# Where the second layer's score mask is added in a four-layer graph kernel: on TensorE or on VectorE

## The chip, the cores and the metric

One core of one Trainium2 chip runs the whole program. The metric is the device time of one execution in microseconds (us). The kernel before was timed three times: 1544.18, 1546.06 and 1546.88 us, median 1546.06.

## What is computed

128 independent graphs of 64 nodes, 256 features each, pass through four graph layers. Each layer is followed by a residual addition and a layer norm. Layer 0 is a graph attention with 4 heads, a second attention and a feed-forward block. Layer 1, the one that the change touches, is a dense attention with 8 heads of 32 features:

```
q, k, v = h @ Wq.T + bq, h @ Wk.T + bk, h @ Wv.T + bv          # split into 8 heads
scores  = einsum('bhqd,bhkd->bhqk', q, k) / sqrt(32)
scores  = where(adj == 0, -inf, scores)
out     = softmax(scores) @ v ;  out @ Wo.T + bo
```

Layer 2 is a sum over neighbours with a weight, layer 3 a small attention with one head.

## The kernel before, in words

The 8192 rows are cut into 32 groups of 256 rows (4 graphs), two tiles of 128 partitions (`T` = 2). Each group passes four stages, A (the heads of layer 0), B (the rest of layer 0), C (layer 1, `dots`) and D (layers 2 and 3, `last`). `pipeline` (line 59) runs them staggered: while group g is in stage A, group g-1 is in B, g-2 in C and g-3 in D. After three opening rounds comes a loop of 28 full rounds, and four shorter rounds end the program. Inside a round every engine takes the steps of the four stages in a fixed sequence, the strings in `ORDER` (line 37): each letter runs that stage's generator on that engine up to its next `yield`. An engine waits in order, so a step whose input is late holds up whatever stands behind it on that engine. SyncE's queue of DMAs has such a string as well (X loads the next group).

The eight banks of PSUM are four rings of two, one for each stage. A bank is taken (`acquire`), filled by TensorE, read by ScalarE or VectorE and released; `evacuated` waits for that release.

Stage C of a round, in the kernel before. On TensorE: the transposes of x1 (line 1214), k, q and v (`mm3`, lines 1068 to 1070), then the scores in two passes, q = 0 and q = 1 (line 1247). Each pass begins with two matmuls of an identity with the mask (line 1251; 256 columns, one for each bank) that open the accumulation, and 32 small matmuls (line 1262) on 32-row tiles of the array that add the products of q and k. The second pass first waits for `s_half`, the end of the first. Each pass is a step of its own, so other stages' steps can stand between them. VectorE then takes the row maximum of each bank (line 980, two of 128x512), subtracts it on the way from the bank to the buffer `sc` (line 985, two), and releases the bank. ScalarE takes the exponential of the whole buffer (line 733, 128x1024), VectorE sums it (line 864), scales the sum and inverts it (lines 868, 871), and GpSimd multiplies (line 555). TensorE transposes the probabilities (line 1275), multiplies them with v (line 1291; line 1283 is a matmul of 4 columns that goes ahead of it) and projects (`mm3`).

Neighbours that the argument needs. Stage A on TensorE: dots for the logits (line 1091), mask and logits (lines 1098, 1100), transposed probabilities (line 1109), the attention in two halves, c0 and c1 (line 1125), the weights of the four heads (`mm3`). Half c1 needs the banks of c0 back: ScalarE copies them (line 638), VectorE takes the remainder (line 899). The softmax of stage A goes over ScalarE (lines 620, 626), VectorE (885, 889, 892) and GpSimd (515). Stage B: two halves of two output tiles (lines 1068 to 1070, w_out), attention (1178), feed-forward (`mm3`, w_ffn, its first product waiting for GpSimd's line 535, the second for 538), then VectorE's y0 (line 945), moments (837, 840, 842), the norm (851), two GpSimd passes (541, 546), moments and the norm again, which yields x1. Stage D: transposes of x2 (1214), two products (w_msg), the adjacency (1319), transposes of x3, h3 (1329), a small attention (1348), and the output.

`norm_apply` (line 851) is used for x1, x2, x3 and the output; `cols_low` (line 965) makes the low part of a transposed x.

Of the kernel before, what the change touches and what calls it, by code (L numbers as in the profile page):

```python
# [5 lines left out]
F32 = mybir.dt.float32  # L6
F32R = mybir.dt.float32r
# [6 lines left out]
P = 128  # L14
# [20 lines left out]


ORDER = {
    "pe": "BABBDBCDADCBCCDACACBDADBCADAAADCCDBBAACAACBC",
    "act": "DABCBABDCAACBCBADAADAABACDBADBDCDBDACACABBCAAACDAABCB",
    "dve": "DCAADADBBDDBDBDAACCCCAACCBCBDDDAADAAAADADACBBBCBCCCBBDB",  # L40
    "pool": "ABCBADCBABDAAABBC",
    "sp": "XBBCDXD",
}


# [87 lines left out]
def build_program(nc, io):  # L133
    groups = io["x"].shape[0] // G
    with ExitStack() as ctx:  # L135
# [20 lines left out]
        eye2 = sb("eye2", [P, NODES], F32)  # L156
        same = sb("same_graph", [P, P], F32R)
        mask0 = sb("mask0", [P, NODES], F32R)
        mask1 = sb("mask1", [P, NODES], F32R)
        ident32 = sb("ident32", [P, P], F32)  # L160
        adj_t = sb("adj_t", [P, P], F32R)
        deg = sb("deg", [P, 1], F32)
# [201 lines left out]
        v_swapped = sem("v_swapped")  # L364
        s_half = sem("s_half")
        s_exp = sem("s_exp")
        s_prob = sem("s_prob")
        o_hi = sem("o_hi")

# [207 lines left out]
        def _(act):  # L577
# [138 lines left out]
            def dots(g, first=False):  # L716

                cols(RC, g, 0, xt1, xt1_hi)
                yield
                for u, dst, bias in ((1, k32, bkc), (2, q32, bqc)):  # L720
                    RC.arrived(act, g, u)
                    for c in range(C):
                        last = sc_.activation(dst[:, c, :], RC.bank(u)[:, c * G:(c + 1) * G], ACT.Identity,
                                              bias=bias[:, c:c + 1])
                    RC.release(last, u)
                    yield
                RC.arrived(act, g, 3)
                RC.release(sc_.activation(v32[:, :, :], RC.bank(3).rearrange("p (t n) -> p t n", t=T), ACT.Copy), 3)
                yield

                for b in range(2):
                    RC.evacuated(act, g, 4 + b)
                sc_.activation(sc, sc, ACT.Exp, scale=DH ** -0.5).then_inc(s_exp, 1)
                yield
                yield
                for t in range(T):
                    RC.arrived(act, g, 6 + t)
                    RC.release(sc_.activation(pt1[:, t, :], RC.bank(6 + t), ACT.Copy), 6 + t)
                    yield
                yield  # L740

                for c in range(C):
                    RC.arrived(act, g, 8 + c)
                    sc_.activation(o1[0][:, c, :], RC.bank(8 + c)[:, 0:G], ACT.Identity, bias=bvc[:, c:c + 1]).then_inc(o_hi, 1)
                yield
                inverse_std(g + 1, mv1, rs1, var1_ready, safe1, rstd1_ready)
# [33 lines left out]
        def _(dve):  # L780
# [47 lines left out]

            ch_a = Chain(dve, a_chain, 4)
            ch_b = Chain(dve, b_chain, 10)  # L830
            ch_c = Chain(dve, c_chain, 8)
            ch_d = Chain(dve, d_chain, 8)

            def moments(ch, src, st, mv, held, done):
# [133 lines left out]
            def dots(g, first=False):  # L968
# [8 lines left out]
                    RD.arrived(dve, g - 1, 0)  # L977
                for b in range(2):
                    RC.arrived(dve, g, 4 + b)
                    ch.add(ve.tensor_reduce(smax[:, 0, 8 * b:8 * b + 8], RC.bank(4 + b).rearrange("p (m n) -> p m n", n=NODES),  # L980
                                            AX_X, ALU.max))
                    yield
                ch.wait()
                for b in range(2):
                    RC.release(ve.tensor_tensor(sc[:, 8 * b:8 * b + 8, :], RC.bank(4 + b).rearrange("p (m n) -> p m n", n=NODES),
                                               bc(col(smax[:, 0, 8 * b:8 * b + 8]), [P, 8, NODES]), ALU.subtract), 4 + b)
                    yield
                dve.wait_ge(s_exp, g + 1)
                yield from inverse_sum(ch, sc, sden[:, 0, :], ok=True, last=s_sum_ready)
                yield  # L990
# [72 lines left out]
        def _(pe):  # L1063
# [162 lines left out]
            def dots(g, first=False):  # L1226
# [17 lines left out]
                    RC.evacuated(pe, g, u)  # L1244
                for b in range(2):
                    RC.acquire(pe, g, 4 + b)
                for q in range(2):
                    if q == 1:
                        pe.wait_ge(s_half, 2 * g + 2)
                    for b in range(2):  # L1250
                        te.matmul(RC.bank(4 + b)[:, q * G:q * G + G].rearrange("p (m n) -> p m n", n=NODES), ident[:, :],
                                  bc(mask1[:, :].rearrange("p (a n) -> p a n", a=1), [P, T * C, NODES]), start=True, stop=False)
                    for t in range(T):
                        for c in range(C):
                            at_ = ((q * T + t) * C + c) * NODES
                            for s in range(2):
                                half = slice(s * NODES, s * NODES + NODES)
                                mine = slice(t * P + s * NODES, t * P + s * NODES + NODES)
                                for b in range(2):
                                    part = slice(32 * (2 * q + b), 32 * (2 * q + b) + 32)  # L1260
                                    done = t == T - 1 and c == C - 1
                                    last = te.matmul(RC.bank(4 + b)[half, at_:at_ + NODES], q32[part, c, mine], k32[part, c, mine],
                                                     start=False, stop=done)
                                    if done and s == 1 and q == 0:
                                        last.then_inc(s_half, 1)
                                    elif done and s == 1:
                                        RC.filled(last, 4 + b)
# [120 lines left out]
```

## Time and profile before

| | |
|---|---|
| median of three runs | 1546.06 us |
| the profiled execution, its reported time | 1546.16 us |
| its span, first to last instruction | 1544.4 us |
| mean granted TensorE clock over the span | 0.970 of full speed |
| TensorE busy | 1309.9 us (85%) |
| VectorE busy | 1033.8 us (67%) |
| ScalarE busy | 889.7 us (58%) |
| GpSimd busy | 630.1 us (41%) |

The profiled execution reported 1.8 us more than its span. Matmuls are pipelined, so a matmul's duration in the trace is its passage and not its price: the price is the distance to the next start. Weight loads (PEld) stand one to a matmul, and their starts show the issue.

### The profile page before, as it was taken

The numbers are of one execution on the slowest core, as the hardware profiler recorded it, in microseconds if no ns is written. First come the engines' busy times: TensorE is split into PE (matmuls) and PEld (weight loads), VectorE is DVE, ScalarE is ACT, GpSimd is POOL, SyncE is SP. The second block draws the span as 40 slices with busy tenths as digits, with TensorE's granted clock in tenths as the row PEclk, the third lists the DMA queues.
The fourth block names the chain that finished last, engine by engine and source line by source line (L and its number), as shares of the span: only waits on it lengthen the run. The fifth ranks groups of instructions, "written<-read, shape, count | busy, mean of one in ns | idle before, by whom it ended". The sixth has DMA issues, their size and how long they took to land. (4 is left out here: it accounts for less than half of the span.)

```text
span 1544.4 us, 40213 instructions
## 1 busy us (share of the span) xinstructions
PE 1309.9 (85%) x14176; PEld 1185.5 (77%) x14176; DVE 1033.8 (67%) x2588; ACT 889.7 (58%) x2794; POOL 630.1 (41%) x571
## 2 busy tenths in 40 slices
PE   0168999999999999999999999999999999999864
PEld 0057888888888888888888888888888888888763
DVE  4224677767776777776776777776777677777553
ACT  1234566666666666666666656666666666666421
POOL 2023444444445444444444544444344544444320
PEclk9998999999999999999999999999999999999875
DMA  4211110111111110111101111011111111010000
GB/s 114 81 31 32 36 42 21 42 42 42 36 34 42 39 42 25 36 42 42 42 27 42 39 42 36 25 42 42 42 34 36 42 39 42 19 42 24 24 13 16
DMA packets 68958, 59.33 MB, mean 38 GB/s; under 512 B 6625, under 2 KB 68513, under 8 KB 68801
## 3 DMA queue, kind: packets, MB, share of 16 engines
q1 hardware_dynamic: 68432, 58.22, 12.8%
q0 software_dynamic: 496, 0.73, 0.3%
q8 instruction: 18, 0.29, 0.1%
q14 instruction: 12, 0.09, 0.0%
HBM read 40.05 MB, written 8.39 MB: 31 GB/s over the span
## 5 line engine op out<-in xcount | busy, mean ns | idle before, releaser
L520 POOL TENSOR_TENSOR heads_lo<-work,heads_hi 128x512 fp32r<-128x512 f32 x128 | 164.3, 1294 | 122.7 <-ACT heads_hi L661 122.6
L667 ACT ACTIVATE work<-work,eps 128x2 f32<-128x2 f32 x160 | 47.3, 296 | 253.5 <-DVE work L842 253.5
L851 DVE TENSOR_SCALAR work<-work 128x256 f32<-128x256 f32 x320 | 144.2, 496 | 43.3 <-ACT work L669 40.7
L1068 PE MATMUL psum<-share,w_heads_hi 128*128 128x256 f32 x512 | 155.5, 304 | 15.3 <-DVE share L899 15.2
L906 DVE TENSOR_SCALAR work<-work 128x512 f32<-128x512 f32 x128 | 99.5, 777 | 80.5 <-ACT work L652 80.4
L1068 PE MATMUL psum<-w_out_hi,heads_hi 128*128 128x258 f32 x512 | 150.8, 294 | 0.1
L1070 PE MATMUL psum<-share,w_heads_lo 128*128 128x256 f32 x512 | 146.3, 286 | 0.0
L1069 PE MATMUL psum<-share,w_heads_hi 128*128 128x256 f32 x512 | 146.2, 285 | 0.0
L1069 PE MATMUL psum<-w_out_lo,heads_hi 128*128 128x258 f32 x512 | 144.7, 283 | 0.0
L1070 PE MATMUL psum<-w_out_hi,heads_lo 128*128 128x258 f32 x512 | 144.3, 282 | 0.0
L567 POOL TENSOR_TENSOR diag<-work,eye 128x128 f32<-128x128 f32 x32 | 12.8, 400 | 319.1 <-ACT work L765 319.1
L837 DVE BATCH_NORM_STATS2 work<-work 128x6 f32<-128x256 f32 x320 | 119.9, 416 | 10.8 <-POOL work L571 5.6
L1068 PEld LDWEIGHTS psum<-share,w_heads_hi 128*128 128x128 f32 x512 | 99.5, 194 | 22.7 <-DVE share L899 18.9
L1069 PEld LDWEIGHTS psum<-share,w_heads_hi 128*128 128x128 f32 x512 | 99.6, 195 | 0.0
L1070 PEld LDWEIGHTS psum<-share,w_heads_lo 128*128 128x128 f32 x512 | 99.1, 194 | 0.0
L652 ACT ACTIVATE work<-psum 128x512 f32<-128x512 f32 x128 | 77.0, 602 | 36.5 <-PE psum L1070 36.5
L638 ACT ACTIVATE share<-psum 128x512 fp32r<-128x512 f32 x128 | 73.1, 598 | 42.8 <-PE psum L1125 42.7
L885 DVE SCALAR_TENSOR_TENSOR work<-psum,work 128x512 f32<-128x512 f32 x32 | 22.1, 692 | 112.6 <-ACT work L620 112.6
L1069 PEld LDWEIGHTS psum<-w_out_lo,heads_hi 128*128 128x128 f32 x512 | 97.3, 190 | 0.0
L1068 PEld LDWEIGHTS psum<-w_out_hi,heads_hi 128*128 128x128 f32 x512 | 96.7, 189 | 0.5 <-POOL heads_lo L520 0.5
L1070 PEld LDWEIGHTS psum<-w_out_hi,heads_lo 128*128 128x128 f32 x512 | 96.9, 189 | 0.0
L1125 PE MATMUL psum<-pt,work 64*128 64x128 f32 x512 | 78.0, 292 | 19.9 <-DVE share L899 11.9
(217 smaller groups left out, 4840.7 us busy)
## 6 DMA issues: line engine op xcount, KB each, us to landing
work<-x_dram SPq DMA_DIRECT2D x64, 256.0 KB, 2.9
work<-xT_dram SPq DMA_DIRECT2D x32, 256.0 KB, 3.2
x_swapped<-x_dram SPq DMA_DIRECT2D x64, 128.0 KB, 3.1
out_dram<-work SPq DMA_DIRECT2D x32, 256.0 KB, 2.2
wh_swapped<-wh SPq DMA_DIRECT2D x64, 64.0 KB, 2.6
v32x<-v SPq DMA_DIRECT2D x64, 64.0 KB, 2.1
h_swapped<-h SPq DMA_DIRECT2D x64, 32.0 KB, 1.9
work<-w_heads_dram SPq DMA_DIRECT2D x1, 1024.0 KB, 5.5
```

The lines of the kernel that those rows point to most:

```text
L520: po.tensor_tensor(ht[1][:, C * h:C * h + C, :], hf[h % 2], ht[0][:, C * h:C * h + C, :].bitcast(F32), ALU.subtract).then_inc(ht_lo, 1)
L638: sc_.activation(zt[0][:, c, :, :].rearrange("p (q e) n -> p q e n", e=2)[:, :, e, :], RA.bank(u).rearrange("p (q n) -> p q n", q=2), ACT. ...
L652: sc_.activation(ex[n % 2], RA.bank(7 + n).rearrange("p (c n) -> p c n", c=C), ACT.Exp).then_inc(ex_ready, 1)
L667: sc_.activation(rs[:, :, 0], mv[:, :, 1], ACT.Ln, bias=eps[:, 0:1]).then_inc(safe, 1)
L837: ch.add(ve.bn_stats(st[:, t, :], src[:, t, :]))
L851: add[t](ve.tensor_scalar(dst[:, t, :], src[:, t, :], mv[:, t, 0:1], rs[:, t, 0:1], ALU.subtract, ALU.mult))
L885: RA.release(ve.scalar_tensor_tensor(lg, RA.bank(1).rearrange("p (m n) -> p m n", n=NODES), SLOPE / (1.0 - SLOPE), lg, ALU.mult, ALU.add), 1)
L906: ch.add(ve.tensor_scalar(ex[n % 2], ex[n % 2], 1.0, -1.0, ALU.min, ALU.add))
L1068: te.matmul(out, lhs[0], rhs[0], start=start, stop=False)
L1069: te.matmul(out, lhs[0], rhs[1], start=False, stop=False)
L1070: return te.matmul(out, lhs[1], rhs[0], start=False, stop=stop)
L1125: last = te.matmul(o, rows_[half, t, c * P:c * P + P], pt0[half, t, :, s * NODES:(s + 1) * NODES], start=True, stop=True)
```

## The change

On TensorE, each pass's two mask matmuls go. Ahead of the passes stand two matmuls of 4 columns instead, one for each bank, and one ahead of the second pass; the score matmuls each write their own block with `start=True, stop=True`. On VectorE, the two operations that read a bank become additions of the mask into `sc`, and release the banks; then one maximum and one subtraction go over the whole buffer in place. ScalarE's exponential waits for a semaphore of that subtraction instead of for the banks. `mask1` becomes a plain float32 tile. All five order strings are replaced.

```diff
 ORDER = {
-    "pe": "BABBDBCDADCBCCDACACBDADBCADAAADCCDBBAACAACBC",
-    "act": "DABCBABDCAACBCBADAADAABACDBADBDCDBDACACABBCAAACDAABCB",
-    "dve": "DCAADADBBDDBDBDAACCCCAACCBCBDDDAADAAAADADACBBBCBCCCBBDB",
-    "pool": "ABCBADCBABDAAABBC",
-    "sp": "XBBCDXD",
+    "pe": "BABBBDCDADCCBDCACCABDDABDACAAACCDBBACACAABDC",
+    "act": "ADCBBABDCAACBCDABAADADDBAACCBBDABADCACABBDCAACAAABDCB",
+    "dve": "DCAADDADDDBBDBBCCAACCAACCCBBDDAADAAAACAABBBDBDCDCCBDCBB",
+    "pool": "ACBBADCBDABAAABBC",
+    "sp": "XBBXCDD",
 }
...
-                for b in range(2):
-                    RC.evacuated(act, g, 4 + b)
+                act.wait_ge(s_shifted, g + 1)
                 sc_.activation(sc, sc, ACT.Exp, scale=DH ** -0.5).then_inc(s_exp, 1)
...
                 for b in range(2):
                     RC.arrived(dve, g, 4 + b)
-                    ch.add(ve.tensor_reduce(smax[:, 0, 8 * b:8 * b + 8], RC.bank(4 + b).rearrange("p (m n) -> p m n", n=NODES),
-                                            AX_X, ALU.max))
-                    yield
+                    ins = ve.tensor_tensor(sc[:, 8 * b:8 * b + 8, :], RC.bank(4 + b).rearrange("p (m n) -> p m n", n=NODES),
+                                           bc(mask1[:, :].rearrange("p (a n) -> p a n", a=1), [P, 8, NODES]), ALU.add)
+                    RC.release(ins, 4 + b)
+                    yield
+                for b in range(2):
+                    RC.evacuated(dve, g, 4 + b)
+                ch.add(ve.tensor_reduce(smax[:, 0, :], sc, AX_X, ALU.max))
+                yield
                 ch.wait()
-                for b in range(2):
-                    RC.release(ve.tensor_tensor(sc[:, 8 * b:8 * b + 8, :], RC.bank(4 + b).rearrange("p (m n) -> p m n", n=NODES),
-                                               bc(col(smax[:, 0, 8 * b:8 * b + 8]), [P, 8, NODES]), ALU.subtract), 4 + b)
-                    yield
+                ve.tensor_tensor(sc, sc, bc(col(smax[:, 0, :]), [P, T * H1, NODES]), ALU.subtract).then_inc(s_shifted, 1)
+                yield
...
                 for b in range(2):
                     RC.acquire(pe, g, 4 + b)
+                for b in range(2):
+                    te.matmul(RC.bank(4 + b)[:, 0:4], ident[:, :], ident[:, 0:4], start=True, stop=True)
                 for q in range(2):
                     if q == 1:
                         pe.wait_ge(s_half, 2 * g + 2)
-                    for b in range(2):
-                        te.matmul(RC.bank(4 + b)[:, q * G:q * G + G].rearrange("p (m n) -> p m n", n=NODES), ident[:, :],
-                                  bc(mask1[:, :].rearrange("p (a n) -> p a n", a=1), [P, T * C, NODES]), start=True, stop=False)
+                        te.matmul(RC.bank(4)[:, G:G + 4], ident[:, :], ident[:, 0:4], start=True, stop=True)
...
-                                                     start=False, stop=done)
+                                                     start=True, stop=True)
```

What the new strings move in a round, read letter by letter. TensorE: the two score passes stand together, ahead of c0; h3 stands ahead of c1; the adjacency ahead of v; the small attention of stage D behind the second feed-forward product; x2's transposes behind stage B's last half, directly ahead of x1's. VectorE: y2 (line 1022) ahead of stage A's reciprocal (892); the norm that makes x3 earlier; the two additions ahead of c0's two remainders and maximum and subtraction behind them; the small attention's y3 (1048) and its moments behind y0's; the output's norm and x2's norm behind the second set of x1's moments (837) and ahead of their aggregation. ScalarE: the copy of stage A's probabilities (632) ahead of an exponential of stage B; h3's copies (762, 765) ahead of c1's (638). GpSimd: line 551 ahead of 527, 571 earlier. SyncE: the three loads of x and its swapped rows (440 to 442) ahead of the swap of v (457, 458).

## Rows read from the trace of the kernel before

**Rows 1.** The windows view over 28 rounds: stretch, length, busy PE PEld DVE ACT POOL, clock.
```profile
190.20:1399.30 1209.10, 1114.44 (x12407) 1011.89 (x12406) 879.39 (x2184) 767.13 (x2438) 543.29 (x476) 1.00 0.13 38
```
**Rows 2.** The waits view: total us, times, longest.
```profile
PEld psum L1319 <- issue: 45.7, 29, 1.6
```
**Rows 3.** Timeline of weight loads, one round of the loop: start, duration, [idle before].
```profile
714.50 0.49 PEld L1109 LDWEIGHTS psum<-ident,work 128*128 128x128 f32 x4
...
716.27 0.18 PEld L1125 LDWEIGHTS psum<-pt,work 64*128 64x128 f32 x1 [0.33 <-issue]
...
719.47 0.18 PEld L1125 LDWEIGHTS psum<-pt,work 64*128 64x128 f32 x1 [0.49 <-DVE share L899]
...
720.56 0.97 PEld L1329 LDWEIGHTS psum<-w_last,xt 128*128 128x128 f32 x8
...
729.01 0.19 PEld L1068 LDWEIGHTS psum<-att_hi,w_ffn_hi 128*128 128x128 f32 x1 [0.53 <-POOL att_lo L535]
```
**Rows 4.** Timeline of ScalarE, the same round of the loop.
```profile
717.46 1.08 ACT L638 ACTIVATE share<-psum 128x512 fp32r<-128x512 f32 x2 [0.18 <-PE psum L1125]
719.25 0.60 ACT L759 ACTIVATE xt<-psum 128x512 f32<-128x512 f32 x1 [0.70 <-PE psum L1214]
...
721.96 1.06 ACT L733 ACTIVATE work<-work 128x1024 f32<-128x1024 f32 x1
```
**Rows 5.** Timeline of GpSimd, the same round.
```profile
713.33 1.04 POOL L515 TENSOR_TENSOR work<-work 128x512 f32<-128x512 f32 x1 [1.85 <-DVE work L892]
...
725.11 1.90 POOL L555 TENSOR_TENSOR work<-work 128x1024 f32<-128x1024 f32 x1 [0.97 <-DVE work L871]
727.68 1.27 POOL L535 TENSOR_TENSOR att_lo<-work,att_hi 128x512 fp32r<-128x512 f32 x1 [0.66 <-ACT att_hi L696]
...
742.11 1.30 POOL L546 TENSOR_TENSOR work<-work 128x512 f32<-128x512 f32 x1
```
**Rows 6.** Timeline of VectorE, from line 993 to the end of the round.
```profile
736.68 0.86 DVE L993 SCALAR_TENSOR_TENSOR o_lo<-psum,bvc,o_hi 128x256 fp32r<-128x256 f32 x2
737.46 0.68 DVE L945 TENSOR_TENSOR work<-psum,b_bc 128x512 f32<-128x512 f32 x1
...
739.94 0.73 DVE L851 TENSOR_SCALAR work<-work 128x256 f32<-128x256 f32 x2
...
743.80 0.74 DVE L837 BATCH_NORM_STATS2 work<-work 128x6 f32<-128x256 f32 x2
...
744.80 1.49 DVE L851 TENSOR_SCALAR work<-work 128x256 f32<-128x256 f32 x4
746.31 0.69 DVE L965 TENSOR_TENSOR xt<-psum,xt 128x512 fp32r<-128x512 f32 x1
```
**Rows 7.** Timeline of weight loads, an ending round where the score passes stand together.
```profile
1446.59 0.56 PEld L1262 LDWEIGHTS psum<-k,q 32*64 32x64 f32 x32
1447.40 0.30 PEld L1251 LDWEIGHTS psum<-mask,ident 128*128 128x128 f32 x2 [0.25 <-PE psum L1262]
1447.83 0.56 PEld L1262 LDWEIGHTS psum<-k,q 32*64 32x64 f32 x32
```
**Rows 8.** The same view, the round of the loop: a four-column matmul's load ahead of tiles.
```profile
731.82 0.19 PEld L1283 LDWEIGHTS psum<-ident 128*128 128x128 f32 x1
732.04 0.10 PEld L1291 LDWEIGHTS psum<-pt,v 64*32 64x32 f32 x1
```
**Rows 9.** Timeline of VectorE, the middle of the same round.
```profile
719.33 1.27 DVE L980 TENSOR_REDUCE work<-psum 128x8 f32<-128x512 f32 x2
720.64 1.29 DVE L985 TENSOR_TENSOR work<-psum,work 128x512 f32<-128x512 f32 x2
...
723.05 1.22 DVE L864 TENSOR_REDUCE work<-work 128x16 f32<-128x1024 f32 x1
```
**Rows 10.** Timeline of VectorE: one operation at two lengths in one round.
```profile
728.30 0.93 DVE L906 TENSOR_SCALAR work<-work 128x512 f32<-128x512 f32 x1 [1.02 <-ACT work L652]
...
730.39 0.42 DVE L906 TENSOR_SCALAR work<-work 128x512 f32<-128x512 f32 x1
```

More of the change, by code:

```diff
@@ L158, in build_program @@
         mask0 = sb("mask0", [P, NODES], F32R)
-        mask1 = sb("mask1", [P, NODES], F32R)
+        mask1 = sb("mask1", [P, NODES], F32)
         ident32 = sb("ident32", [P, P], F32)
@@ L366, in build_program @@
         s_exp = sem("s_exp")
+        s_shifted = sem("s_shifted")
         s_prob = sem("s_prob")
@@ L830, in _ @@
             ch_b = Chain(dve, b_chain, 10)
-            ch_c = Chain(dve, c_chain, 8)
+            ch_c = Chain(dve, c_chain, 7)
             ch_d = Chain(dve, d_chain, 8)
```

## The prediction

> **What bounds the kernel now.** I read the windows view first, to see what a round costs, then the waits of the weight loads, then one round of the loop engine by engine.
>
> The loop's 28 rounds take 1209.10 us, so 43.18 us each, at full granted clock throughout; TensorE is busy 92% of that and VectorE 73% [rows 1]. This looks like a kernel bound by TensorE, but no weight is loaded in 7 us of each round (1209.10 less 1011.89, over 28), and the largest repeated wait is 1.6 us, 29 times, ahead of the adjacency product of stage D [rows 1, 2]. So a round is a ring of dependencies through all engines, with TensorE's work as its filling. Two waits look removable and are not independent: the adjacency waits for y2 (line 1022) on VectorE, and right behind it the transposes of line 1109 start at 714.50, 0.13 us after GpSimd's product of line 515 ended (713.33 + 1.04) [rows 3, 5]. Whatever TensorE saves ahead of 714.50 it would wait for there.
>
> The ring, as I read it from 714.50 on: probabilities of stage A (1109), half c0 (716.27), ScalarE's and VectorE's evacuation, half c1 (719.47), first feed-forward product (729.01, which waited for GpSimd's line 535) [rows 3]; then the second product, y0 (737.46), two norms with GpSimd between them, x1 (done at 744.80 + 1.49 = 746.29), the low part of x2's transposes (746.31) and, through stage D's products, the next round's softmax [rows 6]. At c0, c1, the feed-forward and the next product behind line 965 a result of another engine arrives last.
>
> **The change part by part.**
>
> TensorE's own work. The masks that open the second pass cost 0.43 us (1447.40 to 1447.83) [rows 7]; I take the same for the first pass. A four-column matmul ahead of a tiled stretch costs 0.22 us (731.82 to 732.04) [rows 8]; two loads in a row take 0.30 against 0.19 for one, 0.11 more [rows 7, 8], so 0.33. The first pass saves 0.10, the second 0.21: 0.31 us a round, 9 us over 28 rounds. That is the whole gain.
>
> VectorE's own work. Before: two maxima 1.27 and two subtractions 1.29, 2.56 us [rows 9]. After: two additions out of a bank, the form of line 985, 1.29; one maximum over 1024, the form of line 864, 1.22; one subtraction over 1024 inside the buffer, which no row shows. Its bounds are the 1.22 us of that same-sized reduction and the 1.90 us of GpSimd's product of the same operands [rows 5, 9]; I take 1.22, VectorE's own row. Sum 3.73, so 1.17 us more a round, from 73% to 75% of the old round. What hides it: between c0's remainders and c1's copies VectorE waits for ScalarE. By the walk below the subtraction ends some 0.5 us before ScalarE would reach the exponential; beyond that half microsecond each tenth falls on the ring.
>
> ScalarE's new wait for the subtraction: behind it stand the exponentials of stage B, stage D's logits, and the copy that line 535 waits for. By the same walk it ends in time.
>
> Now the ring in the new order, from the transposes of line 1109, which the softmax chain still sets.
>
> 1109 to c0: 1.77 us before [rows 3]. Both score passes now stand in between, and c0 no longer covers `s_half`. In an ending round where the passes adjoin, the first takes 0.81 us to the next load, with 0.25 of waiting, and a pass's loads last 0.56 [rows 7]. Sum: transposes 0.49 [rows 3], two dummies 0.33, first pass 0.81, dummy 0.22, second pass 0.56, some 0.06 of change-over: 2.47. Later by 0.70; line 632's copy, moved ahead of an exponential on ScalarE, is done well before.
>
> c0 to c1: 3.20 before [rows 3]. h3 now stands ahead of c1 and needs x3's copy, which ScalarE makes behind c0's two. From c0's first load to the first copy 1.19 (716.27 to 717.46), a second copy 0.48 later (1.08 for two of 0.60), x3's copy 0.48 after that, 0.60 long, 0.05 to TensorE; then h3, 0.97 plus 0.12: 3.89 [rows 3, 4]. Later by 0.69. The remainders of c0 are ready some 0.7 us earlier; that is what h3's place costs.
>
> c1 to the feed-forward: 9.54 before [rows 3]. Copies 1.19 + 1.08, exponential 1.06 less 0.1 overlap, sum 1.22, the two small operations that invert it 0.55 to 0.84 (the latter between 723.05 + 1.22 and 725.11 before, with another operation between; I take 0.55, as that one moves behind), product 1.90, line 535 1.27, gaps 0.15: 8.32 [rows 4, 5, 9]. Earlier by 1.22: logits of stage D and its small attention no longer stand there, nor do VectorE's subtractions ahead of c1's remainders. The three together: 14.51 before, 14.68 after, +0.17.
>
> Feed-forward to y0: 8.45 before [rows 3, 6]. The same products in nearly the same order; y0 started 0.78 us after o1's remainder (line 993), which stood right ahead of it and now comes ahead of stage A's last head: a gain between 0 and 0.78, of which I take 0.3, as the product had ended within it [rows 6].
>
> y0 to x1: 746.29 - 737.46 = 8.83 before [rows 6]. The stage D attention has moved behind the second product, so its y3 and moments now fall between y0 and x1. They fit under GpSimd's two passes. x1's second moments waited behind x2's norm until 743.80, although line 546 ended at 743.41 [rows 5, 6]: 0.3 comes back. But after these moments the new string puts the output's norm and x2's norm ahead of the aggregation. Four norms take 1.49 [rows 6]: x2's pair, 0.75, comes in; the output's pair, which ran under ScalarE's round trip for the deviation, leaves that trip uncovered, 0.71. So -0.3 + 1.46 = +1.16.
>
> x1 to the next product: VectorE's line 965 and its consumer, unchanged.
>
> A round: +0.17 - 0.3 + 1.16 = +1.03, so **+1.0**. TensorE then waits for x1's transposes and for line 965's part: the saved 0.31 and more is given back there. Over 28 rounds 28 us; the seven opening and ending rounds hold stage C a few times, each with 1.17 us more on VectorE's chain and fewer conflicts, 0 to 4 us, of which I take 1. The profiled execution reported 1546.16 us (1.8 beyond its span), level with the median 1546.06: 1546.2 + 29 = **1575 us**.
>
> Moves costed at nothing. SyncE's loads of x stand ahead of v's swap, so both swaps wait for c1's end and three issues; before, v was first used 12.6 us after c1 began (719.47 to 732.04) [rows 3, 8]; if that cover were gone, the two issues and the landing would fall on the ring. y2 ahead of stage A's reciprocal and the adjacency ahead of v remove the wait of 1.6 us at the adjacency, and the transposes of 1109 wait instead. GpSimd's line 551 fits into its idle time (45% busy) [rows 1].
>
> **A lock between two engines.** The same operation of VectorE takes 0.42 us alone and 0.93 us when it starts at 728.30, inside line 535's stay on GpSimd (727.68 to 728.95); it ends 0.28 after that [rows 5, 10]. The Trainium skill, SBUF — State Buffer, Who interferes with whom, also has a VectorE instruction with two SBUF inputs contend with a GpSimd instruction that reads SBUF, and lets the earlier one hold the ports. By that rule the new subtraction, unlike the old one out of a bank, could hold up stage D's diagonal (line 567), which by the walk has slack; the sum would stay 1575.
>
> **The rivals.**
>
> Faster: the shorter TensorE work comes through. The mechanism is the fill: where TensorE's issue, not a result, ends each stretch, 0.31 us a round leave the time, 1546 - 9 = 1537. For it speaks the 92% [rows 1] and that each order moves a wait away from its old place; against it the waits named above, and that the saving falls ahead of c0, which waited 0.33 us [rows 3]. It decides once x1 is ready 1.3 us earlier than by my walk, within some 8.7 us of y0 instead of 10.0.
>
> No change: the extra norm pair is taken up by slack that I missed, and the ring stays at 43.2: 1546.
>
> Worse: stage B's operation of line 932, now behind the reciprocal, starts just after GpSimd's 1.90 us product and is held until its end. Line 940, ScalarE's copy and line 535 follow late, by up to 1.6 us a round: 1575 + 45 = 1620. For it speaks the 0.93 row [rows 10]; against, that line 932 can start 0.1 us before the product does. By the Trainium skill's rule above the earlier start decides, which would mostly spare this case.
>
> **How the numbers follow.** 0.2% is 3 us, about what a measurement of this kernel can tell from no change. My forecast has 0.60, its own range 1555 to 1596 (+0.3 to +1.7 a round, for the subtraction at 1.90 and 0.2 on each step). Faster 0.23, no change 0.10, worse 0.07. The 80% range reaches from the fast rival, 1537, to 1596; beyond it lie the worse rival and the chance that a wait vanishes altogether. Faster 0.23, same 0.10, slower 0.67.
>
> **What would show it.** Right: rounds of about 44.2 us; c0 about 2.5 us after line 1109, c1 about 3.9 after c0; x1 some 10 us after y0; TensorE waiting for line 851 at the transposes and line 965 behind them, and for line 515, with no wait left at the adjacency. Wrong: a round under 43.2, x1 less than 9.3 us after y0, or an exponential that waits for the subtraction.

## The result, and the profile after

The changed kernel takes 1593.35 us (median of 4 runs, 1589.09 to 1595.52) against 1545.27 us for the kernel before beside it: ratio 1.0307, 95% interval 1.0283 to 1.0331. It is slower by 48 us. The forecast was slower, 1575 us, with a range up to 1596. The profiled execution took 1595.52 us, its span 1593.7.

The windows view of the kernel after: stretch, length, busy PE PEld DVE ACT POOL, granted clock, then DMA.

```profile
190.20:1399.30 1209.10, 1068.36 (x11937) 980.28 (x11938) 867.17 (x2107) 735.77 (x2349) 543.79 (x460) 0.99 0.13 37
551.20:598.20 47.00, 41.90 (x444) 38.36 (x443) 32.08 (x78) 27.32 (x89) 19.57 (x17) 0.93 0.12 35
731.60:776.10 44.50, 39.31 (x444) 36.09 (x444) 32.10 (x78) 27.26 (x89) 20.19 (x17) 1.00 0.13 37
...
560.00:566.80 6.80, 6.11 (x41) 5.26 (x39) 4.86 (x7) 2.44 (x6) 0.40 (x1) 0.50 0.00 0
```

A usual round lasts 44.50 us instead of 43.18 [rows 1], at full clock. Some rounds last 47.00 at a mean clock of 0.93: inside them the granted clock is 0.50, the level of 1.2 GHz instead of 2.4, for 6.8 us. In the same 1209.10 us TensorE is busy 46 us less than before: some 27 rounds fit where 28 did.

The waits of the weight loads in the kernel after: total us, times, longest.

```profile
PEld psum L1217 <- issue: 51.4, 28, 1.9
PEld psum L1332 <- ACT xt L759: 37.5, 32, 1.2
PEld psum L1112 <- issue: 37.0, 28, 1.3
PEld psum L1278 <- issue: 31.8, 28, 1.2
...
PEld psum L1322 <- issue: 2.8, 17, 0.2
```

The adjacency's wait of 1.6 us [rows 2] is gone (line 1322 is the old 1319). In its place TensorE waits ahead of the transposes of stage A's probabilities (line 1112, the old 1109), ahead of h3 (1332, the old 1329), ahead of the transposes of the second layer's probabilities (1278, the old 1275) and, longest, ahead of x1's transposes (1217, the old 1214): 28 to 32 times each. In the usual round above no weight is loaded in 44.50 - 36.09 = 8.41 us, against the 7 of the prediction. What TensorE saved, it waits for, and more.

One round of the kernel after, weight loads: start, duration, what, [idle before].

```profile
737.67 0.42 PEld L1112 LDWEIGHTS psum<-ident,work 128*128 128x128 f32 x4 [1.31 <-issue]
...
740.01 0.18 PEld L1128 LDWEIGHTS psum<-pt,work 64*128 64x128 f32 x1
...
742.83 0.97 PEld L1332 LDWEIGHTS psum<-w_last,xt 128*128 128x128 f32 x8 [1.20 <-ACT xt L759]
743.92 0.18 PEld L1128 LDWEIGHTS psum<-pt,work 64*128 64x128 f32 x1
...
752.29 0.19 PEld L1071 LDWEIGHTS psum<-att_hi,w_ffn_hi 128*128 128x128 f32 x1
```

From the transposes to c0 it is 740.01 - 737.67 = 2.34 us, from c0 to c1 743.92 - 740.01 = 3.91, from c1 to the feed-forward 752.29 - 743.92 = 8.37. Before it was 1.77, 3.20 and 9.54 [rows 3].

VectorE in the same round, from the two new additions to the sum, then from y0 to line 965.

```profile
740.37 1.28 DVE L980 TENSOR_TENSOR work<-psum,mask 128x512 f32<-128x512 f32 x2
...
743.05 1.21 DVE L986 TENSOR_REDUCE work<-work 128x16 f32<-128x1024 f32 x1
744.29 1.23 DVE L989 TENSOR_TENSOR work<-work 128x1024 f32<-128x1024 f32 x1
...
747.18 1.22 DVE L864 TENSOR_REDUCE work<-work 128x16 f32<-128x1024 f32 x1
...
760.36 0.69 DVE L945 TENSOR_TENSOR work<-psum,b_bc 128x512 f32<-128x512 f32 x1 [0.51 <-PE psum L1073]
...
767.02 1.37 DVE L851 TENSOR_SCALAR work<-work 128x256 f32<-128x256 f32 x4
...
769.28 1.58 DVE L851 TENSOR_SCALAR work<-work 128x256 f32<-128x256 f32 x2 [0.67 <-ACT work L670]
770.78 0.68 DVE L965 TENSOR_TENSOR xt<-psum,xt 128x512 fp32r<-128x512 f32 x1
```

Additions, maximum and subtraction take 1.28, 1.21 and 1.23, 3.72 us together. The last pair of norms, the one that makes x1, takes 1.58 us; a pair takes 0.73 at 739.94 [rows 6]. y0 to x1's end is 769.28 + 1.58 - 760.36 = 10.50, against 8.83.

GpSimd in the same round shows what holds that pair. Its first two rows, stage D's diagonal (line 568, the old 567) and the second layer's product (line 556, the old 555), are needed further down.

```profile
744.74 1.04 POOL L568 TENSOR_TENSOR diag<-work,eye 128x128 f32<-128x128 f32 x1 [7.18 <-ACT work L765]
749.04 1.96 POOL L556 TENSOR_TENSOR work<-work 128x1024 f32<-128x1024 f32 x1 [3.27 <-DVE work L871]
...
768.55 1.09 POOL L562 TENSOR_TENSOR work<-work,degb_bc 128x512 f32<-128x512 f32 x1 [2.23 <-DVE work L851]
769.66 1.04 POOL L511 TENSOR_TENSOR diag<-work,eye 128x512 f32<-128x512 f32 x1
```

The pair begins at 769.28 and ends at 770.86. Line 562 runs until 769.64, the diagonal (line 511) until 770.70: the pair's end comes 0.16 us after the diagonal's.

### The profile page after: what moved, and what is told of

Read it like the earlier page. It is cut to its first block and busy times, and to the rows that moved or that the text cites. A ratio compares the mean times of both kernels' runs of the same rounds, so it can differ in the third digit from the quotient of the medians.

```text
span 1593.7 us, 40205 instructions
## 1 busy us (share of the span) xinstructions
PE 1305.1 (82%) x14144; PEld 1193.0 (75%) x14144; DVE 1055.0 (66%) x2588; ACT 885.6 (56%) x2794; POOL 651.4 (41%) x571
## 5 line engine op out<-in xcount | busy, mean ns | idle before, releaser
L851 DVE TENSOR_SCALAR work<-work 128x256 f32<-128x256 f32 x320 | 139.7, 486 | 38.5 <-ACT work L670 37.2
L906 DVE TENSOR_SCALAR work<-work 128x512 f32<-128x512 f32 x128 | 79.0, 617 | 104.6 <-ACT work L653 103.6
L568 POOL TENSOR_TENSOR diag<-work,eye 128x128 f32<-128x128 f32 x32 | 29.4, 918 | 258.2 <-ACT work L765 258.2
L1217 PE MATMUL psum<-ident,work 128*128 128x128 f32 x384 | 63.5, 291 | 64.3 <-DVE work L851 64.3
L556 POOL TENSOR_TENSOR work<-work 128x1024 f32<-128x1024 f32 x32 | 62.8, 1963 | 118.2 <-DVE work L871 118.2
L639 ACT ACTIVATE share<-psum 128x512 fp32r<-128x512 f32 x128 | 69.5, 595 | 65.8 <-PE psum L1128 65.8
L899 DVE TENSOR_TENSOR share<-psum,share 128x512 fp32r<-128x512 f32 x128 | 82.5, 687 | 34.8 <-ACT share L639 34.8
L1217 PEld LDWEIGHTS psum<-ident,work 128*128 128x128 f32 x384 | 45.9, 147 | 73.3 <-issue 51.4
```

The costliest lines, as they stand in the source:

```text
L556: po.tensor_tensor(sc, sc, bc(col(sden[:, 0, :]), [P, T * H1, NODES]), ALU.mult).then_inc(s_prob, 1)
L639: sc_.activation(zt[0][:, c, :, :].rearrange("p (q e) n -> p q e n", e=2)[:, :, e, :], RA.bank(u).rearrange("p (q n) -> p q n", q=2), ACT. ...
L851: add[t](ve.tensor_scalar(dst[:, t, :], src[:, t, :], mv[:, t, 0:1], rs[:, t, 0:1], ALU.subtract, ALU.mult))
L899: RA.release(ve.tensor_tensor(low_, RA.bank(u).rearrange("p (q n) -> p q n", q=2), hi_.bitcast(F32), ALU.subtract), u)
L906: ch.add(ve.tensor_scalar(ex[n % 2], ex[n % 2], 1.0, -1.0, ALU.min, ALU.add))
L1217: last = te.transpose(ring.bank(u)[:, k:k + P], src[:, t, c * P:c * P + P], ident32[:, :])
```

## The experiments

All kernels are read with the same ruler: seven points of the ring in each round, by the timelines, medians over those of the 26 middle rounds that ran at full clock. Each point is a start, but for "x1", which is the end of the last norm ahead of line 965; that norm makes x1, except in e11, where it makes x2. "Mask" is stage A's mask (the load of line 1098 in the code before); the last column but one counts the full-clock rounds.

| kernel | round | 1109–c0 | c0–c1 | c1–ffn | ffn–y0 | y0–x1 | x1–mask | mask–1109 | full clock | median us |
|---|---|---|---|---|---|---|---|---|---|---|
| before | 43.18 | 1.77 | 3.20 | 9.54 | 8.45 | 8.83 | 2.17 | 9.21 | 26 | 1545.27 |
| after | 44.50 | 2.34 | 3.91 | 8.37 | 8.07 | 10.49 | 2.06 | 9.26 | 23 | 1593.35 |
| e1_old_order | 44.37 | 1.77 | 3.20 | 10.73 | 8.45 | 8.82 | 2.18 | 9.22 | 22 | 1586.65 |
| e2_old_mask | 44.80 | 2.69 | 3.91 | 8.36 | 8.08 | 10.48 | 2.05 | 9.23 | 20 | 1605.50 |
| e3_norms_behind | 43.88 | 2.34 | 3.91 | 8.36 | 8.08 | 9.77 | 2.20 | 9.23 | 10 | 1616.50 |
| e4_diag_later | 44.15 | 2.34 | 3.91 | 8.37 | 8.08 | 9.76 | 2.48 | 9.22 | 13 | 1614.74 |
| e5_fill | 44.45 | 2.34 | 3.92 | 8.36 | 8.08 | 10.50 | 2.06 | 9.19 | 26 | 1583.47 |
| e6_norms_fill | 43.83 | 2.34 | 3.91 | 8.37 | 8.08 | 9.79 | 2.22 | 9.14 | 26 | 1566.41 |
| e7_before_softmax_first | 43.80 | 1.79 | 3.18 | 9.56 | 8.45 | 8.84 | 1.30 | 10.67 | 26 | 1562.98 |
| e8_after_softmax_first | 44.18 | 2.34 | 3.92 | 8.36 | 8.08 | 9.78 | 1.03 | 10.67 | 6 | 1646.77 |
| e9_before_exp_first | 44.04 | 2.25 | 3.61 | 9.54 | 8.45 | 8.83 | 1.30 | 10.07 | 26 | 1572.73 |
| e10_h3_behind_c1 | 43.71 | 2.34 | 3.16 | 9.00 | 8.07 | 9.77 | 2.20 | 9.16 | 26 | 1564.68 |
| e11_h3_and_norms | 44.83 | 2.34 | 3.17 | 9.00 | 8.07 | 9.48 | 3.61 | 9.16 | 19 | 1609.15 |

### Which half costs: the mask's place or the order

e1_old_order is the changed kernel with the five order strings of before, and e2_old_mask, the same exchange the other way, is the kernel before with the five new strings.

```diff
 ORDER = {
-    "pe": "BABBBDCDADCCBDCACCABDDABDACAAACCDBBACACAABDC",
+    "pe": "BABBDBCDADCBCCDACACBDADBCADAAADCCDBBAACAACBC",
...
-    "sp": "XBBXCDD",
+    "sp": "XBBCDXD",
```

> The changed kernel with the five order strings of the kernel before: the mask on VectorE, nothing else moved. Theory ring (both halves cost, each by where it stands on the ring): additions, maximum and subtraction now stand in a row between c0's and c1's remainders, 3.73 us instead of 2.56, so the product behind c1's remainders starts 1.2 us later and a round takes 44.2 to 44.5 us: 1575 to 1590. Theory order (the new strings alone lose the time): 1546 less 9 us of saved TensorE work, 1537. Theory mask (the longer work on VectorE alone loses it, whatever the order): about 1593, as the changed kernel.

> The kernel before with the five new order strings: the mask still opens the accumulation on TensorE, maxima and subtractions read the banks. Theory ring: the norms ahead of the aggregation, h3 ahead of c1 and both score passes ahead of c0 are all here, and TensorE's 0.31 us a round come back ahead of c0: 44.5 + 0.3 = 44.8 us a round, 1593 + 9 = 1602 (1590 to 1610). Theory order: the same, 1602. Theory mask: 1546, as the kernel before.

Measured: e1 1586.65 us, ratio 1.0266 (1.0242 to 1.0291); e2 1605.50 us, ratio 1.0386 (1.0361 to 1.0411). Both theories that would have put the whole cost into one half fall. In the old order the mask's move costs 44.37 - 43.18 = 1.19 us a round, all of it between c1 and the feed-forward (9.54 to 10.73): the 1.17 us more of VectorE's own work, fully on the ring. The new order alone costs 1.62. Both together cost 1.32: within the new order the mask's move gains 0.30 us (44.80 to 44.50), which is TensorE's saving between 1109 and c0 (2.69 to 2.34); no other stretch moves by more than 0.03. So the new order does hide VectorE's extra work, and pays more for that than the work had cost.

The two kernels with the new order also show a lock. The lines view of GpSimd in e2, then in the kernel after: count, busy, mean ns of one.

```profile
L567 POOL TENSOR_TENSOR diag<-work,eye 128x128 f32<-128x128 f32 x32 | 12.8, 398 | 272.2 <-ACT work L765 272.2
```

```profile
L568 POOL TENSOR_TENSOR diag<-work,eye 128x128 f32<-128x128 f32 x32 | 29.4, 918 | 258.2 <-ACT work L765 258.2
```

It is the same operation in the same order of work. The mean of 918 ns mixes two lengths. In 26 of 32 rounds the diagonal starts under the new subtraction and takes about 1.04 us; in the round shown above it starts at 744.74, inside the subtraction (744.29 to 745.52), and ends 0.26 us behind it. In the other six it meets no subtraction and takes 0.40 us. One of these, VectorE and then GpSimd in the kernel after:

```profile
564.39 1.23 DVE L989 TENSOR_TENSOR work<-work 128x1024 f32<-128x1024 f32 x1
```

```profile
566.07 0.40 POOL L568 TENSOR_TENSOR diag<-work,eye 128x128 f32<-128x128 f32 x1 [8.95 <-ACT work L765]
```

In e2 the subtractions of the loop end at least 0.4 us before the diagonal starts. So e2 shows the diagonal alone, and not what a subtraction out of a bank would do beside it.

### The pair of norms that makes x1

e3_norms_behind (the first edit) is the kernel after with the output's and x2's norms behind x1's aggregation; e4_diag_later (the second) is the kernel after with GpSimd's diagonal one step later, so that stage C's step ahead of it, the bias addition of line 552, comes first.

```diff
-    "dve": "DCAADDADDDBBDBBCCAACCAACCCBBDDAADAAAACAABBBDBDCDCCBDCBB",
+    "dve": "DCAADDADDDBBDBBCCAACCAACCCBBDDAADAAAACAABBBDBDCDCCBBDCB",
...
-    "pool": "ACBBADCBDABAAABBC",
+    "pool": "CABBADCBDABAAABBC",
```

> The changed kernel with one move on VectorE: the aggregation of x1's second moments (840, 842) ahead of the output's norm and x2's norm, so that the two pairs run while ScalarE makes the deviation. Theory ring: the uncovered trip, 36.77 + 0.24 to 37.68 in the round read, is covered, and the norms that make x1 end 0.65 to 0.9 us earlier; 18 to 25 us less, 1568 to 1575, and fewer rounds of 47 us. Rival (TensorE's own work bounds that stretch, as its loads run back to back until 2.3 us before x1's transposes): no change, 1593.

> The changed kernel with one move on GpSimd: line 552 (which waits for x1) ahead of line 511, so that the diagonal no longer runs while VectorE makes x1. Theory lock: the pair of norms falls from 1.58 us to 0.75 to 0.9, x1 is ready 0.7 to 0.8 earlier; the diagonal is ready later and TensorE waits for it up to 0.4 us: 5 to 20 us less, 1573 to 1588. Rival (the second norm is long for another reason): the pair stays at 1.5 us and the later diagonal costs time, 1593 to 1620.

Measured: e3 1616.50 us, ratio 1.0479 (1.0436 to 1.0522); e4 1614.74 us, ratio 1.0452 (1.0416 to 1.0488). In each, y0 to x1 falls by the 0.7 us that was looked for (10.49 to 9.77 and 9.76), and a round at full clock is shorter by 0.62 and 0.35 us. The causes differ. x1's norms in e4, then in e3 (VectorE and GpSimd; the six norms of a round stand in one row):

```profile
776.97 0.84 DVE L851 TENSOR_SCALAR work<-work 128x256 f32<-128x256 f32 x2 [0.67 <-ACT work L670]
```

```profile
773.17 2.77 DVE L851 TENSOR_SCALAR work<-work 128x256 f32<-128x256 f32 x6
```

```profile
774.68 1.11 POOL L562 TENSOR_TENSOR work<-work,degb_bc 128x512 f32<-128x512 f32 x1 [2.56 <-DVE work L851]
775.75 1.09 POOL L511 TENSOR_TENSOR diag<-work,eye 128x512 f32<-128x512 f32 x1
```

In e4 the diagonal no longer follows line 562, and the pair takes 0.84 us in place of 1.58: this shows the lock. In e3 the pair still takes 1.5 us, its second norm held until line 562 ends. It starts 0.66 us earlier, because the other two pairs now run while ScalarE makes the deviation: this shows the uncovered trip, and the lock stays. A kernel with both moves was not run.

In total both are slower than the kernel after by over 20 us. In e3 neither theory allowed that; in e4 the total lies in the rival's range, though the rival's pair of 1.5 us is gone. Only 10 and 13 of the 26 rounds ran at full clock, against 23. The other rounds of e4 took 45.4 to 47.7 us. The lock is shown; its removal is worth nothing while the clock falls.

### The clock

Before, the clock never falls in the loop [rows 1]. In the kernel after it falls to 0.50 three times there, each time for 6.8 us that begin some 0.5 us behind c0's start, after the wait ahead of line 1112 and before the wait ahead of h3, which they take in. The loads of x3's transposes and of h3 in such a stretch (560.03 to 566.85):

```profile
561.28 0.86 PEld L1217 LDWEIGHTS psum<-ident,work 128*128 128x128 f32 x4
563.23 1.80 PEld L1332 LDWEIGHTS psum<-w_last,xt 128*128 128x128 f32 x8 [1.09 <-ACT xt L759]
```

The eight loads of h3 take 1.80 us instead of 0.97. e5_fill and e6_norms_fill give TensorE throwaway products in those two waits, in the kernel after and in e3.

```diff
+                RA.acquire(pe, g, 2)
+                for _ in range(8):
+                    te.matmul(RA.bank(2)[:, 0:G], ident[:, :], wp[0][:, 0, 0, :], start=True, stop=True)
                 pe.wait_ge(prob_ready, g + 1)
-                RA.acquire(pe, g, 2)
...
+                for _ in range(8):
+                    te.matmul(RD.bank(5)[:, 0:G], ident[:, :], wp[0][:, 0, 0, :], start=True, stop=True)
                 RD.evacuated(pe, g, 4)
```

> The changed kernel with TensorE given throwaway work inside its two waits of the softmax: eight products of 128 x 128 by 128 x 256 into the bank it has just taken, ahead of the wait for the probabilities (line 1112, 1.3 us a round), and eight ahead of the wait for the copy of x3 (head 3's transpose, 1.2 us). Eight of them should take 0.9 to 1.0 us, so they fit inside the waits and the ring of waits keeps its length. Theory clock (the changed kernel's three slow rounds of 47.0 us come from TensorE's clock falling to 0.50 in just these waits): no round of the loop falls, all stand at 44.4 to 44.7 us, 1582 to 1589 us. Rival (the falls have another cause, or the fill is not what the clock wants): still some rounds at 47 us or more, 1591 to 1600 us. If the fill reaches past the waits, full-clock rounds grow by up to 0.4 us and the time by up to 11 us in either case.

> The kernel of e3_norms_behind with the same two fills. There the rounds at full clock were 43.88 us and only 10 of 26 were at full clock. Theory clock: with the fills all rounds stand at 43.8 to 44.1 us, 1564 to 1574 us, some 45 us less than without them. Rival (the slow rounds of e3 come from the order of VectorE's work itself): 1605 to 1625 us as before.

Measured: e5 1583.47 us, ratio 1.0249 (1.0232 to 1.0266); e6 1566.41 us, ratio 1.0130 (1.0113 to 1.0147). Both came out as the clock theory had them. Every round of both loops is at full clock. The windows view of e5, over the loop and over the 47.00 us that held a slow round in the kernel after:

```profile
190.20:1399.30 1209.10, 1120.36 (x12439) 1033.39 (x12440) 871.52 (x2118) 745.76 (x2383) 547.07 (x462) 1.00 0.13 37
```

```profile
551.20:598.20 47.00, 43.72 (x480) 40.33 (x478) 33.30 (x81) 29.92 (x100) 21.12 (x18) 1.00 0.12 35
```

The ring is unchanged to 0.1 us (44.45 against 44.50), so throwaway work in two waits took 10 us from the kernel after and 50 us from e3, at the same length of the ring.

### Looking for a shorter ring

If the ring is what sets the time, then an earlier softmax shortens it. e7_before_softmax_first (against the kernel before, the first edit) and e8_after_softmax_first (against e3, the second) exchange one step in TensorE's order, so that stage A's mask goes ahead of stage D's product.

```diff
-    "pe": "BABBDBCDADCBCCDACACBDADBCADAAADCCDBBAACAACBC",
+    "pe": "BABBDBCADDCBCCDACACBDADBCADAAADCCDBBAACAACBC",
...
-    "pe": "BABBBDCDADCCBDCACCABDDABDACAAACCDBBACACAABDC",
+    "pe": "BABBBDCADDCCBDCACCABDDABDACAAACCDBBACACAABDC",
```

> The kernel before, mask still on TensorE, with one exchange in TensorE's order: the step of stage A with the mask and the diagonals goes ahead of stage D's product that stood before it, so that the second layer's scores are complete 0.9 to 1.4 us earlier. Theory ring (the time of a round is the length of one ring of waits, from the mask over the softmax, feed-forward and norms back to the mask, 43.2 us before): the stretch from the mask to the softmax's transposes (9.21 us) gets shorter by 0.9 to 1.4 us, rounds of 41.8 to 42.3 us, 1510 to 1521 us. Rival TensorE (the kernel before is bound by TensorE's own work, whose sum does not change): 43.2 us, 1541 to 1550 us. If the shorter round brings the clock down: up to 1535 us.

> The kernel of e3_norms_behind (mask on VectorE, x1's norms behind the agg copies) with the same exchange in TensorE's order. Theory ring: most of the wait of 1.3 us before line 1112 goes, full-clock rounds of 42.5 to 42.9 us; with that wait gone the clock falls in fewer rounds than in e3, 1525 to 1560 us. Rival TensorE: 43.9 us at full clock as in e3. Rival clock unchanged: rounds of 42.7 us at full clock, but 16 of 26 still low, 1570 to 1585 us.

Measured: e7 1562.98 us, ratio 1.0118 (1.0098 to 1.0138); e8 1646.77 us, ratio 1.0659 (1.0618 to 1.0699). All the theories miss. The mask is 0.87 us earlier in e7 (x1–mask 2.17 to 1.30), and yet line 1109 comes 1.46 us later behind it. ScalarE's timeline, first of the kernel before, then of e7, in a like round:

```profile
665.14 0.65 ACT L754 ACTIVATE mj_hi<-psum 128x512 fp32r<-128x512 f32 x1
666.33 0.84 ACT L723 ACTIVATE k<-psum,bkc 128x256 f32<-128x256 f32 x2 [0.54 <-PE psum L1070]
667.05 0.35 ACT L626 ACTIVATE work<-work 128x64 f32<-128x64 f32 x1
```

```profile
668.71 0.60 ACT L754 ACTIVATE mj_hi<-psum 128x512 fp32r<-128x512 f32 x1 [0.99 <-PE psum L1070]
670.15 0.84 ACT L723 ACTIVATE k<-psum,bkc 128x256 f32<-128x256 f32 x2 [0.84 <-PE psum L1070]
670.88 0.35 ACT L626 ACTIVATE work<-work 128x64 f32<-128x64 f32 x1
```

In front of the softmax's exponentials (line 626) stand the copies of mj and k. Their products went behind the mask, so the copies wait 0.99 and 0.84 us in place of 0 and 0.54, and the exponentials with them. In e8 the same happens, its wait ahead of line 1112 is 1.56 us long instead of gone, and 20 rounds of 26 are below full clock.

e9_before_exp_first takes e7 and puts the other queues in accord.

```diff
-    "pe": "BABBDBCADDCBCCDACACBDADBCADAAADCCDBBAACAACBC",
-    "act": "DABCBABDCAACBCBADAADAABACDBADBDCDBDACACABBCAAACDAABCB",
-    "dve": "DCAADADBBDDBDBDAACCCCAACCBCBDDDAADAAAADADACBBBCBCCCBBDB",
+    "pe": "BABBDBCADDCBCCADCACBDADBCADAAADCCDBBAACAACBC",
+    "act": "DABCBABADCACBCBADAADAABACDBADBDCDBDACACABBCAAACDAABCB",
+    "dve": "DCAAADDBBDDBDBDAACCCCAACCBCBDDDAADAAAADADACBBBCBCCCBBDB",
```

> The kernel of e7_before_softmax_first (mask on TensorE, stage A's mask step ahead of stage D's product), with the other engines' orders made to fit: ScalarE takes stage A's exponentials ahead of the copies of mj and k, VectorE takes the reciprocal (line 892) ahead of line 1016, TensorE takes the softmax's transposes (line 1109) ahead of the adjacency product (line 1319). In e7 the stretch from the mask to line 1109 grew from 9.21 to 10.67 us although the mask was earlier. Theory queue (there the exponentials stood in ScalarE's queue behind mj's copy, whose product the exchange had put 1.3 us later): the growth goes, rounds of 42.8 to 43.2 us instead of 43.8, 1536 to 1547 us. Rival TensorE (the product that was put behind is itself on the ring): rounds of 43.6 to 43.9 us, 1556 to 1566 us.

Measured: 1572.73 us, ratio 1.0186 (1.0155 to 1.0217), rounds of 44.04 us, outside both ranges. Mask to 1109 falls from 10.67 to 10.07, but 1109 to c0 and c0 to c1 grow by 0.46 and 0.43, and the round is longer than in e7. GpSimd in a round of e9, then the weight loads:

```profile
724.33 1.04 POOL L515 TENSOR_TENSOR work<-work 128x512 f32<-128x512 f32 x1 [1.49 <-DVE work L892]
```

```profile
725.27 0.19 PEld L1068 LDWEIGHTS psum<-w_proj_hi,xt 128*128 128x128 f32 x1 [1.46 <-ACT k L723]
...
726.71 0.46 PEld L1109 LDWEIGHTS psum<-ident,work 128*128 128x128 f32 x4
```

The softmax's product (line 515) ends at 725.37, 8.73 us behind the mask's load of 716.64, against 9.11 in the kernel before: the exponentials do come early. But the copies of k now stand behind them, and TensorE waits 1.46 us for a bank of k ahead of v's product, which stands ahead of line 1109. In either order of the two on ScalarE, TensorE waits for the one that stands behind.

e10_h3_behind_c1 undoes the place of h3 in e6 by the first two strings (its fill goes with the wait); e11_h3_and_norms adds the third, another order of VectorE's last norms, to e10.

```diff
-    "pe": "BABBBDCDADCCBDCACCABDDABDACAAACCDBBACACAABDC",
-    "act": "ADCBBABDCAACBCDABAADADDBAACCBBDABADCACABBDCAACAAABDCB",
+    "pe": "BABBBDCDADCCBDCACCABDADBADCAAACCDBBACACAABDC",
+    "act": "ADCBBABDCAACBCDABAADABAADDCCBBDABADCACABBDCAACAAABDCB",
...
-    "dve": "DCAADDADDDBBDBBCCAACCAACCCBBDDAADAAAACAABBBDBDCDCCBBDCB",
+    "dve": "DCAADDADDDBBDBBCCAACCAACCCBBDDAADAAAACAABBBDBDCDCCDBBBC",
```

> The kernel of e6_norms_fill (rounds of 43.83 us, 1566 us) with head 3's product put back behind c1 as in the kernel before (TensorE, and its copies on ScalarE behind c1's), its fill left out with the wait that it stood in. Theory ring: c0 to c1 falls from 3.91 to 3.2 us; 0.3 to 0.5 us of it reaches the feed-forward, since the exponential of the second layer stands behind c1's copies; rounds of 43.3 to 43.5 us, 1551 to 1559 us. Rival VectorE (the second layer's addition, maximum and subtraction set the time of the feed-forward whatever c1 does): 43.8 us, 1563 to 1570 us. Rival clock (with that fill gone it falls again): some rounds 2 us and more longer, over 1570 us.

> The kernel of e10_h3_behind_c1 with VectorE's last steps in the order: norm of stage D, statistics of z0, norm of x1, norm of x2. Theory ring: the stretch from y0 to the norms' end falls from 9.8 to about 9.2 us since one pair of norms moves into an idle stretch of 0.5 us and beside GpSimd; rounds of 42.7 to 43.1 us, 1534 to 1548 us, level with the kernel before. Rival lock (the pair that moves is then held by GpSimd's beta addition as a pair was in the kernel before, 1.5 instead of 0.75 us): no gain over e10, 43.3 to 43.6 us, 1551 to 1562 us.

Measured: e10 1564.68 us, ratio 1.0133 (1.0111 to 1.0155), rounds of 43.71; e11 1609.15 us, ratio 1.0426 (1.0406 to 1.0447), rounds of 44.83. In e10 c1 comes 0.75 us earlier and the feed-forward only 0.1: the numbers are those of the rival VectorE. VectorE's timeline of e10, then ScalarE's:

```profile
687.29 1.23 DVE L989 TENSOR_TENSOR work<-work 128x1024 f32<-128x1024 f32 x1
688.43 1.28 DVE L899 TENSOR_TENSOR share<-psum,share 128x512 fp32r<-128x512 f32 x2
690.08 1.22 DVE L864 TENSOR_REDUCE work<-work 128x16 f32<-128x1024 f32 x1 [0.37 <-ACT work L733]
```

```profile
688.48 0.39 ACT L762 ACTIVATE h<-psum 128x260 f32<-128x260 f32 x1
688.89 0.21 ACT L765 ACTIVATE work<-h 128x4 f32<-128x4 f32 x1
689.01 1.04 ACT L733 ACTIVATE work<-work 128x1024 f32<-128x1024 f32 x1
```

The subtraction ends at 687.29 + 1.23 = 688.52. An exponential that began there would have been 0.5 us earlier; h3's copies, now ahead of it, use that up. So VectorE's row of additions, maximum and subtraction leaves at most 0.5 us to gain here, ScalarE's order takes that, and c1 has slack. e11 lies outside both of its ranges. There x1's pair, which runs ahead of line 562, takes 0.73 us and ends 8.83 us behind y0, as in the kernel before: the lock is off once more. But x2 comes last and TensorE's transposes of x2, which stand ahead of x1's, wait for it: x1–mask 2.20 to 3.61.

No kernel beats the one before. The best with the mask on VectorE, e10 and e6, both with throwaway products, are 1.3% slower.

## Why the prediction was right in its direction, and what was mis-sized

Step by step, forecast against the kernel after:

- **TensorE's own work**, 0.31 us saved a round: 0.30 by e2 against the kernel after, 0.35 between 1109 and c0 (2.69 to 2.34).
- **VectorE's own work**, +1.17: 3.72 instead of 2.56, so 1.16. The subtraction, priced between 1.22 and 1.90 and taken at 1.22, takes 1.23. It ends at 744.29 + 1.23 = 745.52, 0.57 us before ScalarE comes to the exponential (746.09, of 1.06); the forecast said some 0.5. In the old order, where this cover is not there, e1 shows the whole 1.19 on the ring.
- **1109 to c0** 2.47 forecast, 2.34 measured; **c0 to c1** 3.89 and 3.91; **c1 to the feed-forward** 8.32 and 8.37; **feed-forward to y0** 8.15 and 8.07. Each is within 0.13. **x1 to the next product** was to stay: 11.38 (2.17 + 9.21) before, 11.32 after, with the adjacency's wait down to 2.8 us in all and the one ahead of line 1112 in its place, as forecast.
- **y0 to x1** is the step that missed: 9.99 forecast, 10.49 measured. The sequence was right, but it carried over 0.75 us for each pair of norms. The pair of x2 had been put ahead of x1's aggregation, and GpSimd begins line 562 when x2 is there and goes on to the diagonal. So x1's pair now falls under two GpSimd operations and takes 1.58 instead of 0.75. That is 0.83 more, of which 0.5 shows, as the rest of the stretch came some 0.3 shorter than priced. e4, which parts them, gives 0.7 us back. e3 gives 0.7 back by another term, the uncovered trip of 0.71, which the forecast had priced rightly. The section on the lock had named the mechanism, from the 0.93 against 0.42 row [rows 10], and weighed it only at line 567 and at line 932.
- **A lock between two engines**: the new subtraction does hold up the diagonal of stage D, 1.04 us against 0.40, and no round of the loop waited for it, as forecast. By the Trainium skill (SBUF — State Buffer, Who interferes with whom) a VectorE instruction contends with GpSimd's reads when it has two SBUF inputs. The trace of the kernel after agrees: the diagonal takes 1.04 us under the subtraction with both inputs in SBUF and 0.40 us where the two do not meet.
- **The rivals.** "Worse" (line 932 caught by GpSimd's 1.96 us product) did not come: line 932 takes 0.37 us and starts at 748.88, 0.16 us ahead of the product. "Faster" needed x1 within some 8.7 us of y0; it took 10.49. "No change" needed slack for the extra pair of norms, and there was none.

The round came to +1.32 where +1.03 was forecast; the 0.5 of y0 to x1 accounts for that, less 0.2 in smaller differences. The sum then misses again, outside the ring: 28 x 1.32 is 37 us, and the profiled execution is 49.4 us longer. The forecast took full clock over from the kernel before without a word on what the new waits would do to it. Three slow rounds of the loop cost 2.5 us each, 7.5 us; the rest, about 5 us, lies in the opening and ending rounds. e5 puts the price of the falls at 1593.35 - 1583.47 = 9.9 us. Without them the changed kernel is 38 us slower, against 29 forecast.

That the range still held the result is in part luck. Its upper end was worked out for a subtraction of 1.90 us, which took 1.23, and for 0.2 us on each step, which all but one kept. What filled it to within 3 us of 1596 was the held pair of norms and the clock, for which it had no term.

## What to carry to other kernels

Where a round is a ring through all engines, price a change by the ring's stretches, in the old order and in the new: here work that was moved off the busiest engine gained 0.30 us of 43 in an order made for it and cost 1.19 in the order that was there. A step that is moved changes which pairs of VectorE and GpSimd operations run side by side, so look through each new neighbourhood for the lock, not only at the operation that was rewritten. And when a wait of TensorE is split into several, look at the granted clock before believing a shorter round: e3 was 0.6 us a round better at full clock and 23 us worse in all.

## What the runs showed of the hardware

TensorE's clock fell although no wait of a loop round was longer than 1.9 us. In the kernel before, one wait of 1.6 us a round [rows 2] left the clock at 1.00 through the loop. In e1, with that wait and one of 1.7 us ahead of the product behind c1's remainders, it fell in four rounds of 26. In the kernel after, with four waits of over 1 us a round, among them 1.31 ahead of line 1112 and 1.20 ahead of h3, it fell to 0.50 in three rounds of 26, in e8 with 1.56 us ahead of line 1112 in 20. The fall shown above begins at 560.03, and h3's wait only at 561.28 + 0.86 = 562.14, so that wait did not set it off. In e10, where only the wait ahead of line 1112 was filled and h3 stood behind c1, the clock stayed up although c1 waited 1.54 us. In e11 the fall moved to where its waits had moved, ahead of the transposes and the next product; the weight loads there, then the windows view:

```profile
500.22 0.86 PEld L1219 LDWEIGHTS psum<-ident,work 128*128 128x128 f32 x8 [1.26 <-issue]
502.29 0.19 PEld L1071 LDWEIGHTS psum<-w_msg_hi,xt 128*128 128x128 f32 x1 [1.21 <-DVE xt L965]
```

```profile
502.60:506.00 3.40, 3.40 (x14) 2.85 (x13) 0.23 (x1) 0.00 (x0) 0.97 (x1) 0.50 0.16 39
506.00:509.40 3.40, 3.40 (x27) 3.12 (x26) 0.91 (x2) 2.33 (x10) 0.81 (x2) 1.00 0.00 0
```

The Trainium skill (TensorE: Matmul & The Clock Gate, A second HAM failure mode: psum-queue depth-cycling) describes a clock that swings because the engine idles briefly and often. The trace agrees with that much: two and more waits of 1.1 to 1.9 us stand in each round where it fell, and in the kernel after and in e3 filling two of them ended the falls. Which of the waits of a round decide, and why just these three rounds fell in the kernel after, with the same waits in all of them, stays open.

Throwaway work in a wait can pay: sixteen products a round, some 2 us of TensorE, made e3 some 3% faster (1616.50 to 1566.41 us) at the same length of the ring.
